# Gated slot attention, one core: even sequences reversed and packed with odd ones, and half of the scan growth on another engine

**Trace summary.** The page is one execution under the profiler, slowest core; times in us unless marked ns, Lnnn a source line. Parts: engine busy times, 40 slices in busy tenths (PEclk is TensorE's granted clock), DMA queues, the critical chain, the costliest instruction groups (busy, mean ns, idle before and its releaser), DMA issues. The chain is left out here.

```text
span 2759.3 us, 53911 instructions
## 1 busy us (share of the span) xinstructions
PE 2552.5 (93%) x15488; PEld 1986.1 (72%) x15488; DVE 1910.0 (69%) x4556; ACT 1715.2 (62%) x3869; POOL 1463.5 (53%) x1644
## 2 busy tenths in 40 slices
PE   6999999999999999999999999999999998589999
PEld 4777777777777777777878777877777777345555
DVE  3788786868687878787878787877787784761111
ACT  3777776767676767676767676767776772331111
POOL 2666665656566656666666565656565663110000
PEclk9999999999999999999999999999999996699999
DMA  1000000000000000000000000000000000100000
GB/s 46 6 8 8 7 8 5 8 6 9 6 7 8 5 10 4 11 4 11 4 11 4 11 4 11 4 11 4 11 4 11 4 1 1 49 0 8 8 8 8
DMA packets 47070, 24.73 MB, mean 9 GB/s; under 512 B 18305, under 2 KB 45441, under 8 KB 46721
## 3 DMA queue, kind: packets, MB, share of 16 engines
q1 hardware_dynamic: 46720, 20.55, 2.8%
HBM read 18.44 MB, written 2.10 MB: 7 GB/s over the span
## 5 line engine op out<-in xcount | busy, mean ns | idle before, releaser
L517 DVE SCALAR_TENSOR_TENSOR conv<-pj,taps,conv 128x510 f32<-128x510 f32 (+2 forms) x768 | 567.4, 739 | 37.2 <-ACT conv L700 30.2
L450 POOL TENSOR_TENSOR levels<-levels 128x512 f32<-128x512 f32 x384 | 459.3, 1196 | 172.1 <-ACT levels L689 167.6
L856 PE MATMUL pj<-normT,w_in 128*128 128x512 f32 x1024 | 502.9, 615 | 1.7 <-DVE conv L517 1.7
L887 PEld LDWEIGHTS xb<-a_lev,lT 128*128 128x128 f32 x3072 | 393.6, 197 | 127.7 <-issue 121.0
L906 PE MATMUL xb<-eP,levels 128*128 128x64 f32 (+1 forms) x3328 | 443.6, 276 | 4.7 <-DVE mix_own L553 4.7
L906 PEld LDWEIGHTS xb<-eP,levels 128*128 128x128 f32 x3328 | 420.6, 197 | 6.9 <-DVE mix_own L553 6.6
L887 PE MATMUL xb<-a_lev,lT 128*128 128x64 f32 x3072 | 402.1, 275 | 6.7 <-ACT lT L721 3.1
L553 DVE COPY_PREDICATED mix_own<-masks,xb 128x256 f32<-128x256 uint32 x448 | 233.9, 522 | 183.1 <-PE xb L906 182.9
L455 POOL TENSOR_TENSOR a_lev<-a_own,masks 128x256 f32<-128x256 f32 x448 | 353.8, 790 | 1.3 <-ACT a_own L785 1.3
L462 POOL TENSOR_TENSOR eP<-eT,levels 128x256 f32<-128x256 f32 x448 | 332.0, 747 | 0.0
L532 DVE TENSOR_TENSOR part<-xb,levels 128x256 f32<-128x256 f32 x448 | 188.6, 421 | 158.4 <-PE xb L887 150.1
(11 more groups left out here) (128 smaller groups left out, 4550.6 us busy)
## 6 DMA issues: line engine op xcount, KB each, us to landing
w_in<-in_L_attn_Ww SPq DMA_DIRECT2D x16, 128.0 KB, 2.2
w_in<-in_L_attn_Wk SPq DMA_DIRECT2D x16, 128.0 KB, 2.8
w_in<-in_L_attn_Wq SPq DMA_DIRECT2D x16, 128.0 KB, 2.2
w_in<-in_L_attn_Wv SPq DMA_DIRECT2D x16, 128.0 KB, 2.2
wo_raw<-in_L_attn_Wo SPq DMA_DIRECT2D x16, 128.0 KB, 2.1
out<-resid SPq DMA_DIRECT2D x4, 512.0 KB, 2.9
resid<-in_L_attn_hidden_states SPq DMA_DIRECT2D x1, 1536.0 KB, 8.1
wf<-in_L_attn_Wf SPq DMA_DIRECT2D x16, 64.0 KB, 1.9
```

The source lines that it names most:

```text
L450: pool.tensor_tensor(grown(level(i, k + 1), k), grown(level(i, k), k), block_ends(level(i, k), k), ALU.mult).then_inc(grow_done, 1)
L517: dve.scalar_tensor_tensor(dst[:, :, back:], src[:, :, :SEQ - back], taps[:, n, KW - 1 - back:KW - back], dst[:, :, back:], ALU.mult, ALU. ...
L856: last = pe.matmul(pj[n % 2][:, :], w_in[:, n, k, :], normT[:, k, cols(a.u, TT)], start=(k == 0), stop=(k == KT - 1))
L887: last = pe.matmul(xb[0][:, cols(ch, P // 2)], turned_w, a_lev[:, k, ch, :], start=True, stop=True)
```

**Old kernel.**

| what | value |
|---|---|
| median of three runs | 2759.13 us |
| profiled execution's own span | 2759.3 us |
| TensorE matmul (PE) busy | 2552.5 us, 93% |
| TensorE weight load (PEld) busy | 1986.1 us, 72% |
| VectorE (DVE) busy | 1910.0 us, 69% |
| ScalarE (ACT) busy | 1715.2 us, 62% |
| GpSimd (POOL) busy | 1463.5 us, 53% |

**Computes.**

```python
def step(carry, xs):                       # one token t, per sequence and head; all vectors are 128 long
    Sk, Sv = carry
    q_t, k_t, v_t, w_t, g_t, b_t = xs
    gt = jnp.exp(g_t)                      # g = log_sigmoid(...), so gt is a sigmoid: the decay
    bw = b_t[:, :, None] * w_t             # w = l2norm(silu(short_conv(h @ Ww))): the source
    Sk = Sk * gt[:, :, None, :] + k_t[..., :, None] * bw[:, :, None, :]
    Sv = Sv * gt[..., None] + bw[..., None] * v_t[:, :, None, :]
    s = jnp.einsum('bhd,bhdm->bhm', q_t, Sk) * SCALE
    a = jax.nn.softmax(s, axis=-1)
    o_t = jnp.einsum('bhm,bhmd->bhd', a, Sv)
    return ((Sk, Sv), o_t)
...
q = short_conv(h @ Wq, cq); k = short_conv(h @ Wk, ck); v = short_conv(h @ Wv, cv); w = short_conv(h @ Ww, cv)
o = o * jax.lax.rsqrt(jnp.mean(o * o, axis=-1, keepdims=True) + EPS)
o = o * norm_w * jax.nn.sigmoid(gate)
return o @ Wo
```

**Modification.** The first sequence of each pair is stored backwards in time. Then the odd blocks of one sequence and the even places of the other lie so that both fill one operand, and levels 0 to 6 use two products of 128 columns in place of four of 64. The growing lines of both sequences lie end to end in `scan`; before each level ScalarE copies the half that is needed later into `halves`. The decay half of each growth stays on GpSimd, the source half goes to VectorE. Further: the cuts are made in two instructions in place of seven, from products that a predicated copy has merged; the diagonal of the mix is four multiplications; level 0 is transposed too; the projection of w is written in two halves; and a product with an antidiagonal turns the denominators of the reversed sequences.

```diff
+def backwards(ap, n):
+
+    return bass.AP(tensor=ap.tensor, offset=ap.offset + (n - 1), ap=[list(ap.ap[0]), [-1, n]])
...
-        level0 = sb("level0", [P, NP, 2, TT])
-        levels = sb("levels", [P, 2, LV - 1, 2, TT])
+        scan = sb("scan", [P, NP, 2 * TT])
+        halves = sb("halves", [P, 2, LV - 1, TT])
...
+        def moved(i, k):
+
+            return walk(scan[:, i.u, :], 0, (2 ** (k + 1), TT // 2 ** (k + 1)), (TT + 2 ** k, 2), (1, 2 ** k))
+
+        def half(i, k):
+
+            return halves[:, i.u % 2, k, :]
+
+        def packed(ap, k):
+
+            return ap.rearrange("p (n two h) -> p n two h", two=2, h=2 ** k)
+
+        def picked(ap, k):
+
+            return walk(ap, 0, (2 ** (k + 1), P // 2 ** k), (SEQ + 2 ** k, 2), (1, 2 ** k))
+
+        def not_picked(ap):
+
+            return walk(ap, 1, (2, P), (SEQ - 1, 2))
+
+        def right(i, k):
+
+            return packed(half(i, k)[:, 0:SEQ], k) if k < 7 else walk(scan[:, i.u, :], 0, (2 * P, 1), (TT + P, 2), (1, P))
+
+        def left(i, k, n):
+
+            if k < 7:
+                return half(i, k)[:, SEQ + n * P:SEQ + (n + 1) * P]
+            return scan[:, i.u, 2 * P:3 * P] if n == 0 else scan[:, i.u, 7 * P:8 * P]
...
+                        h = 2 ** k
+                        at_least(pool, keep_done, i.times(7, k + 1))
                         if k == 0:
-                            at_least(pool, f_read, i.times(1, 1))
-                            at_least(pool, silu_done, i.times(4, 1))
-                            at_least(pool, mix_full, i.times(LV, -LV))
-                        else:
-                            at_least(pool, grow_done, i.times(7, k))
-                            at_least(pool, carry_done, i.times(7, k))
-                        pool.tensor_tensor(grown(level(i, k + 1), k), grown(level(i, k), k),
-                                           block_ends(level(i, k), k), ALU.mult).then_inc(grow_done, 1)
-
-                    def cut(k):
-
-                        pool.tensor_tensor(a_lev[:, k].rearrange("p c (n h) -> p c n h", h=2 ** k),
-                                           chunk_odd(a_own[:, :, :], k), mask_all(k), ALU.mult).then_inc(cut_done, 1)
+                            at_least(pool, tok_full, i.times(1, 1))
+                        else:
+                            at_least(pool, decay_done, i.times(7, k))
+                            at_least(pool, source_done, i.times(7, k))
+                        line = scan[:, i.u, :]
+                        pool.tensor_tensor(walk(line, 0, (2 * h, P // h), (TT + h, 2), (1, h)), packed(half(i, k)[:, 0:SEQ], k),
+                                           walk(line, h, (2 * h, P // h), (TT - 1, 2), (0, h)), ALU.mult
+                                           ).then_inc(decay_done, 1)
...
+                    def cut(low, high):
+
+                        n = high - low
+                        pool.tensor_tensor(walk(a_lev[:, low], 0, (NS * P, n), (1, NS * P)),
+                                           walk(a_own[:, 2], 0, (0, n), (1, NS * P)),
+                                           walk(masks[:, low, 0], 0, (NS * P, n), (1, NS * P)), ALU.mult
+                                           ).then_inc(cut_done, 1)
...
-                    grow(b, 2)
+                    grow(b, 1)
+                    if b is not None:
+                        at_least(pool, merged, b.times(1, 1))
+                        at_least(pool, x_full, b.times(LV))
+                        cut(0, 3)
                     if c is not None:
                         at_least(pool, et_read, c.times(1, 1))
                         at_least(pool, mix_full, c.times(LV))
                     weigh(0)
-                    for k in range(1, LV):
-                        if k + 2 < LV - 1:
-                            grow(b, k + 2)
-                        if b is not None and k < 7:
-                            at_least(pool, x_full, b.times(LV))
-                            cut(k)
-                        weigh(k)
+                    grow(b, 2)
+                    weigh(1)
+                    if b is not None:
+                        cut(3, 7)
+                    for k in range(3, 7):
+                        grow(b, k)
+                        weigh(k - 1)
                         if k == 5 and a is not None:
...
+                    def grow_source(i, k):
+
+                        if i is None:
+                            return
+                        h = 2 ** k
+                        at_least(dve, keep_done, i.times(7, k + 1))
+                        if k > 0:
+                            at_least(dve, source_done, i.times(7, k))
+                        dve.tensor_tensor(walk(scan[:, i.u, :], SEQ, (2 * h, P // h), (TT + h, 2), (1, h)),
+                                          packed(half(i, k)[:, SEQ:TT], k),
+                                          walk(half(i, k), 2 * h - 1, (2 * h, P // h), (1 - 2 * h, 2), (0, h)), ALU.mult
+                                          ).then_inc(source_done, 1)
...
-                        dve.scalar_tensor_tensor(ms[:, :], lb[:, 0:NC], 1.0 / P, den_eps[:, :], ALU.mult, ALU.add
-                                                 ).then_inc(ms_ready, 1)
+                        dve.scalar_tensor_tensor(ms[:, NS:NC], lb[:, NS:NC], 1.0 / P, den_eps[:, NS:NC], ALU.mult, ALU.add)
+                        dve.tensor_scalar(ms[:, 0:NS], lb[:, 0:NS], 1.0 / P, None, ALU.mult).then_inc(ms_ready, 1)
+                    if b is not None:
+
+                        at_least(dve, own_read, b.times(1, 1))
+                        dve.sem_inc(mix_seen, 1)
+                        dve.copy_predicated(a_own[:, 2:4, :], walk(below[:, :], 0, (0, NS), (1, P)).bitcast(U32),
+                                            a_own[:, 0:2, :]).then_inc(merged, 1)
...
-                        dve.sem_inc(mix_seen, 1)
-                        dve.copy_predicated(mix_own[:, :, :], ident_all().bitcast(U32),
-                                            own_mix[:, :].unsqueeze(2).broadcast_to([P, NC, P])).then_inc(diag_done, 1)
+                        for ch in range(NC):
+                            last = dve.tensor_scalar(mix_own[:, ch, :], ident[:, :], own_mix[:, ch:ch + 1], None, ALU.mult)
+                        last.then_inc(diag_done, 1)
...
+                    grow_source(b, 1)
                     tap_back(W, 2)
                     tap_back(W, 3)
+                    grow_source(b, 2)
...
+                        if k < 4:
+                            grow_source(b, k + 3)
...
-                    def carry(i, k):
+                    def keep_half(i, k):
 
                         if i is None:
                             return
                         if k == 0:
                             at_least(act, mix_full, i.times(LV, -LV))
+                            at_least(act, ep_done, i.times(LV, -LV))
                             at_least(act, silu_done, i.times(4, 1))
                             at_least(act, f_read, i.times(1, 1))
                         else:
-                            at_least(act, grow_done, i.times(7, k))
-                            at_least(act, carry_done, i.times(7, k))
-                        act.activation(carried(level(i, k + 1), k), carried(level(i, k), k), ACT.Copy
-                                       ).then_inc(carry_done, 1)
+                            at_least(act, decay_done, i.times(7, k))
+                            at_least(act, source_done, i.times(7, k))
+                        act.activation(packed(half(i, k), k), moved(i, k), ACT.Copy).then_inc(keep_done, 1)
...
-                    carry(b, 1)
-                    carry(b, 2)
+                    keep_half(b, 1)
...
+                    turned(0)
+                    keep_half(b, 2)
                     tap(K)
-                    carry(b, 3)
...
-                    carry(b, 4)
+                    keep_half(b, 3)
                     turned(2)
                     tap(Q)
-                    carry(b, 5)
+                    keep_half(b, 4)
                     turned(3)
                     silu(K)
...
-                    carry(b, 6)
+                    keep_half(b, 5)
                     turned(4)
                     tap(V)
                     silu(Q)
+                    keep_half(b, 6)
                     turned(5)
...
-                        for k in range(KT):
-                            last = pe.matmul(pj[n % 2][:, :], w_in[:, n, k, :], normT[:, k, cols(a.u, TT)],
-                                             start=(k == 0), stop=(k == KT - 1))
+                        if n == W:
+                            for s in range(NS):
+                                for k in range(KT):
+                                    last = pe.matmul(pj[0][:, cols(s, SEQ)], w_in[:, n, k, :],
+                                                     normT[:, k, cols(NS * a.u + 1 - s, SEQ)],
```

(113 more changed lines are left out.)

137 lines of the change are left out of this document (71 added, 66 removed).

**Effect.** Change in run time: +10.9%.

The changed kernel takes 3055.05 us (four runs, 3050.49 to 3064.43), the kernel before, on the same chip, 2760.44 us: ratio 1.109, 95% interval 1.105 to 1.113. It is slower by 295 us; the forecast was 2740 us.

What follows compares the result with a forecast made beforehand. VectorE was taken to bound the loop in TensorE's place: 31.0 us busy plus 2.4 us of waits make a 33.4 us step, 0.3 less than before, 20 us over 64 steps: 2740 us, range 2655 to 2820.

Steps and rivals of the forecast that it cites:

- TensorE is the limit before and stops being it: Attention loop: TensorE, busy 32.3 of 33.7 us a step, would need about 26 to 28 us and no longer set the pace.
- The forecast saving: TensorE, per step: score and mix groups save 5.5 us, transposes 1.1 us; the antidiagonal products add about 0.5 us.
- VectorE's added work, 3.1 us a step: VectorE in the loop: seven more multiplications of 256 columns per step, 0.45 us each, giving 31.0 us busy.
- The merge and the new diagonal: VectorE in the loop: the new merge and a cheaper diagonal were taken to cancel, adding nothing to its step.
- The waits, 2.4 us a step: VectorE's waits in each loop step, added to 31.0 us of work to give a step of 33.4 us.
- The three waits that it named: VectorE, per step: keeping copy after SiLU about 1.2 us, copy behind the squares of w 0.7, score round trip 0.5.
- GpSimd and ScalarE lose work and don't bound: Attention loop: both engines have less work after the change and do not limit the step; no size given.
- The rival named for slower: Keep-multiply-keep chain through three engines, plus VectorE and GpSimd slowing each other: VectorE's step 34.7 us, 2823 us; chance of slower 0.38.

**Why the prediction was wrong.**

The forecast was 2740 us, range 2655 to 2820; measured was 3055 us, 295 us above the kernel before. The main cause: in the changed order GpSimd computes `rho`, the small scale of the next tile's sources, between the weightings of levels 4 and 5 (its products of probabilities and decays, which TensorE's mix products read). There it waits about 4 us a step for VectorE's small instruction on the sums behind rho, and TensorE waits for the weightings behind it. With rho alone moved behind the weightings the kernel took 2883 us, 172 us less; TensorE's waits for weightings fell from 135.0 to 6.3 us and VectorE's for the mix products from 184.3 to 1.6. Two other parts of the change cost time as well: with the source half of the growth alone moved back from VectorE to GpSimd the kernel took 2959 us, 96 us less, and with the diagonal of the mix alone written by one predicated copy, as before, in place of four multiplications, 2984 us, 71 us less. With all three edits it took 2696 us, 63 us below the kernel before.

- **TensorE is the limit before and stops being it: right.** It was busy 32.3 of a step's 33.7 us. A score or mix group was said to cost 0.84 us as eight instructions of 64 columns and 0.45 us as four of 128; the changed kernel shows 0.44 us in places, 0.52 in the median at full clock, so a little of the saving was missing. The forecast saving was 6.1 us a step. With all three edits the busy time is 2193.8 us, where it had been 2552.5: 5.6 us a step, and a step of the loop has 27.5 us of it (said: 26 to 28). In the changed kernel the saving is only 3.3 us, since TensorE runs part of each step at a granted clock of 0.50.
- **VectorE's added work, 3.1 us a step: right as a sum, wrong in its parts.** Its busy time rose by 192 us, 3.0 us a step. Growth took 214.8 us, 3.4 a step. The merge and the new diagonal had been let cancel: the merge adds 29.3 us, and the diagonal went from 99.4 us to 190.8. The additions into sT took 73 us less than before and the products with `ident` that take the diagonal out of `a_own` 36 us less, which hid this. (The rows don't add up to the 192, as neighbouring instructions overlap in time and smaller rows moved too.)
- **The waits, 2.4 us a step: this is the step that failed.** The forecast step was 31.0 us of work and 2.4 of waits; measured were 30.0 and 9.4. The three waits that it named were there: 2.0 us for keeping copies, ScalarE's copies of what the next level needs (said: 1.9), and 0.5 for the scores (said: 0.5). Not counted were 3.4 us for the mix product, 1.3 for the score product and 1.8 for the sums of squares of the output norm at the head of the step. VectorE's idle time of before, 7.6 us a step, was taken as the mark of a full TensorE that would go with its load. It did not go: it had waited 4.8 us a step for mix and score products together and now waited 4.6, the mix products being held up by GpSimd's order, and even in the best run, where TensorE is busy 81% of the time, VectorE idles 7.6 of 33.9 us.
- **"GpSimd and ScalarE lose work and don't bound": wrong.** GpSimd's share fell from 53% to 39%, and it held the others up by where rho stood in its list, not by its load. The kernel before has nearly the same wait in the loop, but there level 5 is weighed ahead of rho, and TensorE, itself full, didn't wait for it. Before, then changed:

```profile
POOL rho L484 <- DVE rho L627: 212.7, 61, 4.0
```

```profile
POOL rho L520 <- DVE rho L684: 214.7, 54, 4.0
```

- **The rival named for slower** (the chain keep, multiply, keep through three engines, 34.7 us a step, 2823 us) points at a real part. The source half on VectorE cost 68 us where rho alone was moved, 96 us with nothing else changed, and 154 us where rho was moved and the diagonal was one copy. It lacked rho, and against the measured 39.4 us a step its size was too small by far.

The low clock followed from the waits. TensorE's granted clock was 0.50, the 1.2 GHz level, from 1122.0 to 1127.7 us, right behind idle times of 2.0 and 2.6 us, and 1.00 from 1128.3 on, after TensorE had been busy for all of that stretch. The whole run had 0.90, the one with rho moved 0.93, the one with all three edits 0.97. The Trainium skill, TensorE: Matmul & The Clock Gate, Part 1, says that the throttled state is the default and activity releases it; the trace agrees. How much of the 172 us is clock and how much is waiting was not separated. TensorE's busy time, which the low clock lengthens (a mix group took 0.98 us there in the median, 0.52 at full clock), fell by only 26 us with rho moved, so most of the 172 us seems to be waiting.

The Trainium skill, SBUF — State Buffer, Who interferes with whom, says that the port pair that VectorE shares with GpSimd is an exclusive lock, and that `tensor_scalar` can be among those that need it. The trace agrees. Of the 256 multiplications of the diagonal in the changed kernel, 71 had no GpSimd instruction beside them, and each of these took 0.27 or 0.28 us; the others took up to 1.94. One that started 0.08 us behind a GpSimd instruction of 1.83 us took 1.84 us itself, and the next one met the next GpSimd instruction. So four small multiplications can each be held up once; one large copy took 0.75 us.

What stays open: the packing alone was not tried with everything else as before, nor rho moved in the kernel before. The 63 us that the best run gains hold the packing, the two large cuts, the new place of rho and the smaller parts of the change together. An obvious other cure was not tried either: the sums of squares for rho were ready at 1112.9 us in the turn looked at, 6 us before VectorE's small instruction on them, so that instruction could go earlier in VectorE's list and rho stay where it is. With rho at its late place ScalarE waits for it in turn, 181.0 us in the run with rho and the source half moved.

**What to carry to other kernels.**

When work is taken off the limiting engine, list for each other engine the instructions in their fixed order, and ask of each wait what stands behind it and who needs that; an engine at 39%, as GpSimd here, can hold the others up. Idle time of the next engine is not free time until each of its waits has been followed to its source. Put a small instruction that waits for a late result behind work that is ready: here this one move gave 172 us. The change took up to 5.6 us of work a step off the limiting engine, and the step still became 4.7 us longer.

**What was not expected of the hardware.**

- Four float32 multiplications of 128 columns on VectorE cost more beside a busy GpSimd (2.98 us a step) than one predicated copy of 512 columns (0.75 us). That same copy took 1.55 us on average in the kernel before. In both kernels a GpSimd instruction was running as it started (in 63 and 64 of the 64 cases), and it ended 0.58 to 0.70 us after that one each time: for example at 1112.05 us, with GpSimd's multiplication of 512 columns ending at 1111.45, and at 1149.39, with one of 256 columns ending at 1148.80. How much of GpSimd's instruction was left made the difference.
- The gain of an edit depended on the others by a factor of up to 3.5: writing the diagonal by one copy gave 71 us alone, 34 where rho was moved, and 120 where rho and the source half were.
